# Message-passing kernel: second weight on its own semaphore, first transfers reordered, transposed sums added behind tiles 12 to 15

## Chip, cores and metric

One core of a Trainium2 chip. The metric is the device time of one execution in microseconds (us); the engines are TensorE (PE), VectorE (DVE), ScalarE (ACT), GpSimd (POOL) and SyncE (SP).

## What is computed

All data are float32. Two residual blocks follow each other on x, 1250 nodes of 512 values; the change lies in the first:

```python
h = layernorm(x)                                   # 1250 x 512
m = relu(concat([h[src], edge_attr]) @ W1.T + b1) @ W2.T + b2     # 41250 edges, sorted by dst
agg = segment_sum(m, dst)
gi, gh = agg @ W_ih.T + b_ih, h @ W_hh.T + b_hh    # gates: r, z, n of 512 each
h_new = (1 - z) * n + z * h
x = x + h + batchnorm(h_new)
x = x + gated_delta_rule_block(layernorm(x))       # second block: projections, decay, states, output
```

## The kernel before

The kernel is one program in which every engine's instructions are written out by hand in `build`; the order on an engine is the order of the text, and engines wait for each other through semaphores (`wait_ge`, `then_inc`). A DMA adds 16 to its semaphore when it has landed. Each engine that issues DMAs does so in its own order: SyncE and ScalarE plain ones, GpSimd the gathers.

Stage 1, node products (lines 251 to 257, 465 to 482, 694 to 717, 1043 to 1095). W1 is split: its part for h (`w1h`) is applied once to each node, not to each edge. Ten tiles of 128 nodes run through VectorE (statistics, `normalise`), TensorE (four transposes, `first_hidden_T`), ScalarE (`first_hidden_back`), TensorE (`node_product`, L707), VectorE (`node_product_out`, L1053, which adds b1) and SyncE, which stores the tile to `P_dram` (L256). TensorE's order is transposes of tile t + 1, then the product of tile t. SyncE loads the tiles of x and w2 first; ScalarE issues the loads of w1h, b1, the edge lists (`dsti`, `srci`), `padf` and `w1e`. SyncE then waits for each of the ten stored tiles in turn, and only after that comes to its edge loads. VectorE's work on the edge lists (L1075 to L1093) gives the start of each group of edges and the number of passes of the loop, which here is one.

Stage 2, the edge loop. 324 tiles of 128 edges, in 13 bodies of 24 tiles and one of 12. For each tile k GpSimd gathers the rows of `P_dram` by `src` (L405) into one of 12 slots; TensorE multiplies the edge attributes by `w1e` into one of four PSUM banks (`pre`, L731); VectorE adds the two (`add`, L1122), ScalarE applies relu (L492), and TensorE sums the rows by destination with a one-hot matrix into four column groups (`acc`, four tiles at a time, L744). A gather waits for the relu of the tile 12 before it, a `pre` for the add four tiles before it. SyncE loads the attributes, 12 tiles at a time (L262). In each body at tile 11 VectorE makes the one-hot matrix of the next one (`onehot`: comparison L1130, count L1134). The sums of a body are copied by ScalarE (`sums`, L499), transposed by TensorE (`fold`, L752 and L755, behind `pre` of tile 11 of the next body), and added by VectorE in four pieces to `accT` (`acc_add`, L1142), behind tiles 7 to 10 of the next body. The first of the four waits for the fold; the fold waits for the four pieces of the body before.

Stage 3. When all is added, VectorE raises `out_d` (L1159). SyncE then loads `wih` and `whh`, 3 MB each, over memory that the loop used. TensorE multiplies the sums by w2, with b2 in `rows` (L777, L779; 12 steps), and ScalarE copies the result; then come the gates (L800, L805) and all the rest, which the change doesn't touch. TensorE's wait ahead of the w2 product is line 770:

```python
pe.wait_ge(S["out_d"], 1)
pe.wait_ge(S["wih_in"], 48)      # w2, the row b2, and wih: 16 each
```

## Time and profile before

| | us |
|---|---|
| median of 3 runs | 1325.38 (1324.44 to 1326.93) |
| profiled execution | 1322.01 |
| its span in the profile | 1319.9 |
| node products end | 54.5 |
| first gather to last gather | 58.4 to 464.1 |
| edge loop over (`out_d`) | 478.8 |
| first product with w2 | 489.1 |
| TensorE busy over the span | 1165.1 (88%) |
| VectorE busy | 841.2 (64%) |
| ScalarE busy | 488.8 (37%) |
| GpSimd busy | 508.2 (39%) |

The times are the stages in order. Busy shares are means over stages with different limits, so each stage is read by itself. The granted clock of TensorE is 0.952 of full speed over the span; it has two levels, 1.0 (2.4 GHz) and 0.5 (1.2 GHz).

### The profile page before, as it was taken

What the parts mean: (1) busy time and instruction counts of PE and PEld (TensorE: products, weight loads), DVE (VectorE), ACT (ScalarE), POOL (GpSimd) and SP (SyncE); (2) the same over time, 40 slices, a digit from 0 to 9 for tenths busy, and PEclk for the clock granted to TensorE, in tenths of its full rate; (3) what the DMA queues carried; (4) which work ended last, traced back from release to release, by engine and by line L of the source; (5) the groups of instructions that cost most, each with busy time, mean ns of one, the idle gap of its engine ahead of it and who ended that gap; (6) DMA issues with size and microseconds to landing.
All of it is one profiled execution on the core that took longest, in us unless ns stands there. A gap on an engine that the chain in (4) does not pass through costs nothing.

```text
span 1319.9 us, 25750 instructions
## 1 busy us (share of the span) xinstructions
PE 1165.1 (88%) x8142; PEld 540.8 (41%) x8142; DVE 841.2 (64%) x1562; ACT 488.8 (37%) x1044; POOL 508.2 (39%) x655
## 2 busy tenths in 40 slices
PE   6799999999999949999999999987894088999978
PEld 3333333333333324444444555544341045555544
DVE  4466666666666610263544563599999967888886
ACT  1155545455555511122221334652211044555531
POOL 1277777777777700000000000355001056777720
PEclk9899999999999969999999989989897589999989
DMA  5388788888888750300000133268427343434401
GB/s 193 137 258 259 255 259 265 273 257 257 260 258 274 241 216 9 127 0 1 0 0 0 32 111 95 49 152 195 126 80 183 64 126 69 80 72 82 81 13 70
DMA packets 210898, 180.78 MB, mean 137 GB/s; under 512 B 146079, under 2 KB 171935, under 8 KB 210818
## 3 DMA queue, kind: packets, MB, share of 16 engines
q1 hardware_dynamic: 183650, 92.96, 25.8%
q0 software_dynamic: 25920, 84.96, 20.8%
q10 hardware_dynamic: 1248, 1.91, 0.4%
q8 instruction: 38, 0.62, 0.2%
q14 instruction: 42, 0.34, 0.1%
HBM read 150.50 MB, written 29.27 MB: 136 GB/s over the span
## 4 chain that ended last, share of the span: by engine, by line
PE 63%; DVE 15%; DMA 11%; issue 6%; ACT 2%; POOL 2%; DVEq 0%; SPq 0%; ACTq 0%; POOLq 0%
PE psum L731 12%; DMA arena<-P_scratch,arena 8%; PE psum L800 8%; PE psum L805 8%; DVE arena L1327 5%; PE psum L974 4%; PE psum L943 4%; PE psum L829 4%; PE psum L991 4%; PE psum L960 3%; PE psum L777 3%; PE psum L707 3%; PE psum L1035 3%; PE psum L744 3%; DVE accT L1329 2%
## 5 line engine op out<-in xcount | busy, mean ns | idle before, releaser
L405 POOL DMA_INDIRECT arena<-P_scratch,arena x324 | 308.3, 951 | 112.1 <-issue 84.7
L731 PE MATMUL psum<-arena 128*128 128x512 f32 x648 | 308.9, 617 | 20.8 <-DVE arena L1122 14.1
L1122 DVE TENSOR_TENSOR arena<-psum,arena 128x512 f32<-128x512 f32 x324 | 215.2, 688 | 96.6 <-DMA arena<-P_scratch,arena 50.9
L492 ACT ACTIVATE arena<-arena 128x512 f32<-128x512 f32 x324 | 201.9, 630 | 200.3 <-DVE arena L1122 192.6
L731 PEld LDWEIGHTS psum<-arena 128*128 128x128 f32 x648 | 114.0, 191 | 218.1 <-DVE arena L1122 113.8
L414 POOL TENSOR_TENSOR arena<-arena,fixed 128x256 f32<-128x256 f32 x20 | 13.7, 686 | 381.0 <-DMA arena<-GW_scratch 333.0
L829 PE MATMUL psum<-arena,hT 128*128 128x512 f32 x280 | 126.0, 609 | 5.4 <-ACT arena L616 5.4
L800 PE MATMUL psum<-arena 128*128 128x512 f32 x240 | 108.0, 593 | 0.6 <-ACT arena L511 0.6
L805 PE MATMUL psum<-arena,hT 128*128 128x512 f32 x240 | 107.9, 592 | 0.0
L943 PE MATMUL psum<-accT,arena 64*32 64x256 f32 x1280 | 54.9, 393 | 55.2 <-DVEq L1364 53.7
L426 POOL TENSOR_TENSOR arena<-accT,arena 128x512 f32<-128x512 f32 x79 | 82.3, 1042 | 40.6 <-DVEq L1364 38.3
L643 ACT ACTIVATE accT<-psum,arena 128x64 f32<-128x64 f32 x320 | 74.4, 315 | 41.6 <-PE psum L943 41.3
L744 PE MATMUL psum<-arena 128*32 128x512 f32 x648 | 86.3, 605 | 3.9 <-ACT arena L492 3.9
L829 PEld LDWEIGHTS psum<-arena,hT 128*128 128x128 f32 x280 | 54.2, 196 | 72.0 <-issue 66.2
L805 PEld LDWEIGHTS psum<-arena,hT 128*128 128x128 f32 x240 | 45.6, 190 | 57.4 <-issue 57.4
L800 PEld LDWEIGHTS psum<-arena 128*128 128x128 f32 x240 | 44.9, 190 | 54.4 <-issue 53.1
L652 ACT ACTIVATE arena<-psum 128x256 f32<-128x256 f32 x80 | 30.7, 384 | 92.8 <-DVE arena L1388 92.8
L974 PE MATMUL psum<-arena 32*64 32x256 f32 x632 | 53.3, 399 | 11.0 <-DVE arena L1388 6.8
L1175 DVE TENSOR_TENSOR arena<-psum,accT 128x1024 f32<-128x1024 f32 x10 | 12.2, 1225 | 78.8 <-PE psum L805 78.8
L438 POOL TENSOR_TENSOR arena<-accT 128x128 f32<-128x128 f32 x80 | 36.3, 454 | 60.8 <-ACT accT L643 35.2
L1142 DVE TENSOR_TENSOR accT<-accT,psum 128x160 f32 x56 | 18.0, 322 | 64.2 <-PE psum L755 58.2
L991 PEld LDWEIGHTS psum<-arena,accT 64*64 64x64 f32 x1280 | 43.8, 134 | 31.7 <-issue 31.7
(206 smaller groups left out, 1535.0 us busy)
## 6 DMA issues: line engine op xcount, KB each, us to landing
arena<-ea_T SPq DMA_DIRECT2D x27, 768.0 KB, 6.1
arena<-P_scratch,arena POOLq DMA_INDIRECT x324, 3.8
KV_scratch<-arena SPq DMA_DIRECT2D x20, 256.0 KB, 2.7
L_scratch<-arena SPq DMA_DIRECT2D x20, 256.0 KB, 3.5
A_scratch<-arena SPq DMA_DIRECT2D x20, 256.0 KB, 4.8
arena<-KV_scratch SPq DMA_DIRECT2D x80, 64.0 KB, 1.9
accT<-X_scratch SPq DMA_DIRECT2D x80, 64.0 KB, 2.1
accT<-A_scratch SPq DMA_DIRECT2D x80, 64.0 KB, 2.1
```

The source lines that it names most:

```text
L405: nc.gpsimd.indirect_dma_start(pg[:, k % PGN, :], None, P_dram, bass.IndirectOffsetOnAxis(ap=srci[:, k:k + 1], axis=0)).then_inc(landed[k ...
L426: nc.gpsimd.tensor_tensor(sdec4[:, :, hh], state4[:, :, hh], GamC[:, :, bass.ds(c, 1), hh * X:(hh + 1) * X].rearrange("p s c n -> p s (c n ...
L492: nc.scalar.activation(rl[:, k % RLN, :], pg[:, k % PGN, :], ACT.Relu).then_inc(S["relu_ok"], 1)
L731: nc.tensor.matmul(psum[:, k % RB, :], ea[:, k // LAST % 2, (k % LAST) * TP:(k % LAST + 1) * TP], a["w1e"], start=True, stop=True).then_in ...
L744: nc.tensor.matmul(psum[W * j:W * j + W, 4, :], oh[:, b % 2, k - b * BODY, :], rl[:, k % RLN, :], start=(u % GT == 0), stop=(u == last), s ...
L800: m = nc.tensor.matmul(psum[0:TP, q + g_, :], aggT[:, k, rows_], wih[:, k, g_ * D:(g_ + 1) * D], start=(k == 0), stop=(g_ == 2 and k == KC ...
L805: m = nc.tensor.matmul(psum[0:TP, q + g_ + (g_ == 2), :], hT[:, k, rows_], whh[:, k, g_ * D:(g_ + 1) * D], start=(g_ == 2 and k == 0), sto ...
L829: m = nc.tensor.matmul(psum[:, VRING[n % 4] if n >= 0 else proj_bank(m_), :], hT[:, k, t * 128:(t + 1) * 128], proj[w][:, k, :], start=(k ...
L943: m = nc.tensor.matmul(psum[at_:at_ + 32, 4 * hh + w_, 0:256], kqs[q][64 * h2:64 * h2 + 64, 2 * hh + s_, 1 - w_, :], state[64 * h2:64 * h2 ...
L974: m = nc.tensor.matmul(psum[64 * h2:64 * h2 + 64, 4 * hh + s_, 256:512], kvg[r // 2][rows_, r % 2, hh * 64:hh * 64 + 64], ups[rows_, hh * ...
L991: m = nc.tensor.matmul(psum[rows_, 4 * hh + 3, 0:64], abd[r // 2][rows_, r % 2, g_, :], usb[r % 2][rows_, g_ * 64:(g_ + 1) * 64], start=(e ...
L1122: nc.vector.tensor_tensor(pg[:, slot, :], psum[:, k % RB, :], pg[:, slot, :], ALU.add)\
```

## The change

It has these parts:

- w2 and the row b2 count on a new semaphore `w2_in`. TensorE waits for `w2_in` ahead of the w2 product, and for `wih_in` and `whh_in` ahead of the gates.
- All first loads are issued by SyncE: x tile 0, w1h, b1, x tiles 1 to 9, w1e, dst, src, padf, w2. `w1e` counts on `ids_in` (now 64), for which TensorE waits ahead of the edge loop.
- ScalarE issues the ten stores of node products: tile t - 3 behind its work on tile t, the last three at the end. SyncE goes straight on to the edge loads.
- VectorE takes the node product of tile t - 3, not t - 5, in its loop over t; tile 7 comes behind the group starts, tiles 8 and 9 at the end.
- The four `acc_add` of a body come behind tiles 12 to 15 of the next body instead of 7 to 10. The last body has only 12 tiles, so the four of body 12 come after the loop over tiles, ahead of the four of body 13.

```diff
--- before.py
+++ after.py
@@ -230,7 +230,7 @@
             *(f"tok_in{k}" for k in range(NT)), "w1_in", "ids_in", "consts", "dve", "pool", "ln_mv", "ln_std", "ln_h", "ln_T", "ln_hT",
             "P_mm", "P_sb", *(f"P_out{k}" for k in range(4)), "spans", "base_ok", "pass_ok", 
             "ea_in0", "ea_in1", "pre_mm", "pre_add", "acc_mm", "oh_ok", "sums_ok", "fold_mm", "acc_add",
-            "relu_ok", "out_d", "gather_go", "wih_in", "whh_in", "vec_in",
+            "relu_ok", "out_d", "gather_go", "w2_in", "wih_in", "whh_in", "vec_in",
             "agg_mm", "agg_sb", "gate_mm", "gate_rd", "rz_pre", "rz", "n_pre", "n_ok", "x1_ok",
             "wsm_in", "wk_in", "wq_in", "wvg_in", "cst_in", "z_mm", "z_ok", "sq_ok", "sq_rd", "kq_ok", "kqT_mm", "kqT_ok", "kt_st",
             "sm_mm", "ab_pre", "ab_ok", "gw_ok", "gw_in", "v_st0", "v_st1", "wo_ok",
@@ -250,10 +250,14 @@
         def _(sp):
             for t in range(NT):
                 sp.dma_start(xt[:, t, :], io["x"][t * TP:(t + 1) * TP, :]).then_inc(S[f"tok_in{t}"], 16)
-            sp.dma_start(w2, io["w2_T"].rearrange("(k p) n -> p k n", p=128)).then_inc(S["wih_in"], 16)
-            for t in range(NT):
-                sp.wait_ge(S["P_sb"], t + 1)
-                sp.dma_start(P_dram[t * TP:(t + 1) * TP, :], pw[:, t % 4, :]).then_inc(S[f"P_out{t % 4}"], 16)
+                if t == 0:
+                    sp.dma_start(w1h, io["w1h_T"].rearrange("(k p) n -> p k n", p=128)).then_inc(S["w1_in"], 16)
+                    sp.dma_start(a["b1"], io["b1"].to_broadcast([TP, D])).then_inc(S["w1_in"], 16)
+            sp.dma_start(a["w1e"], io["w1e_T"]).then_inc(S["ids_in"], 16)
+            sp.dma_start(dsti, io["dst_t"]).then_inc(S["ids_in"], 16)
+            sp.dma_start(srci, io["src_t"]).then_inc(S["ids_in"], 16)
+            sp.dma_start(a["padf"], io["padf"]).then_inc(S["ids_in"], 16)
+            sp.dma_start(w2, io["w2_T"].rearrange("(k p) n -> p k n", p=128)).then_inc(S["w2_in"], 16)
             n = passes(sp)
             with sp.Fori(0, n + 1) as p:
                 for b in range(2 * NB - 1):
@@ -261,7 +265,7 @@
                     sp.wait_ge(S["pre_mm"], p * ET + max(b + 1, 2) * LAST)
                     sp.dma_start(ea[:, b % 2, :], io["ea_T"][:, b * LAST * TP:(b + 1) * LAST * TP]).then_inc(S[f"ea_in{b % 2}"], 16)
 
-            sp.dma_start(rows[:, :], io["b2"]).then_inc(S["wih_in"], 16)
+            sp.dma_start(rows[:, :], io["b2"]).then_inc(S["w2_in"], 16)
             sp.wait_ge(S["out_d"], 1)
             sp.dma_start(wih, io["wih_T"].rearrange("(k p) n -> p k n", p=128)).then_inc(S["wih_in"], 16)
             sp.dma_start(whh, io["whh_T"].rearrange("(k p) n -> p k n", p=128)).then_inc(S["whh_in"], 16)
@@ -396,7 +400,7 @@
 
             for q in range(4):
                 pool.wait_ge(S[f"P_out{q}"], 16 * len(range(q, NT, 4)))
-            pool.wait_ge(S["ids_in"], 48)
+            pool.wait_ge(S["ids_in"], 64)
             with pool.Fori(0, n + 1) as p:
                 for k in range(ET):
 
@@ -462,12 +466,9 @@
 
         @block.scalar
         def _(act):
-            act.dma_start(w1h, io["w1h_T"].rearrange("(k p) n -> p k n", p=128)).then_inc(S["w1_in"], 16)
-            act.dma_start(a["b1"], io["b1"].to_broadcast([TP, D])).then_inc(S["w1_in"], 16)
-            act.dma_start(dsti, io["dst_t"]).then_inc(S["ids_in"], 16)
-            act.dma_start(srci, io["src_t"]).then_inc(S["ids_in"], 16)
-            act.dma_start(a["padf"], io["padf"]).then_inc(S["ids_in"], 16)
-            act.dma_start(a["w1e"], io["w1e_T"]).then_inc(S["w1_in"], 16)
+            def node_product_store(t):
+                act.wait_ge(S["P_sb"], t + 1)
+                act.dma_start(P_dram[t * TP:(t + 1) * TP, :], pw[:, t % 4, :]).then_inc(S[f"P_out{t % 4}"], 16)
 
             def first_hidden_back(t):
                 act.wait_ge(S["ln_T"], t + 1)
@@ -479,7 +480,11 @@
                 nc.scalar.activation(rstd[:, t:t + 1], rstd[:, t:t + 1], ACT.Sqrt).then_inc(S["ln_std"], 1)
                 if t >= 1:
                     first_hidden_back(t - 1)
+                if t >= 3:
+                    node_product_store(t - 3)
             first_hidden_back(NT - 1)
+            for t in range(NT - 3, NT):
+                node_product_store(t)
 
             act.sem_inc(S["relu_ok"], PGN)
             act.sem_inc(S["sums_ok"], 1)
@@ -713,13 +718,14 @@
                 if t + 1 < NT:
                     first_hidden_T(t + 1)
                 if t == 0:
-                    pe.wait_ge(S["w1_in"], 48)
+                    pe.wait_ge(S["w1_in"], 32)
                 node_product(t)
             pe.sem_inc(S["pre_mm"], 2 * LAST)
             pe.sem_inc(S["acc_mm"], RLN)
             pe.sem_inc(S["fold_mm"], 1)
             n = passes(pe)
             pe.wait_ge(S["P_sb"], NT)
+            pe.wait_ge(S["ids_in"], 64)
             with pe.Fori(0, n + 1) as p:
                 def pre(k):
 
@@ -767,7 +773,7 @@
 
 
             pe.wait_ge(S["out_d"], 1)
-            pe.wait_ge(S["wih_in"], 48)
+            pe.wait_ge(S["w2_in"], 32)
             for m_ in range(12):
                 c_, b_ = m_ // 3, m_ % 3
                 lo, hi = NR * b_ // 3, NR * (b_ + 1) // 3
@@ -788,6 +794,7 @@
 
 
             pe.wait_ge(S["agg_sb"], 12)
+            pe.wait_ge(S["wih_in"], 16)
             pe.wait_ge(S["whh_in"], 16)
             for t in range(NT):
                 if t >= 2:
@@ -1059,11 +1066,11 @@
                 nc.vector.tensor_scalar(rstd[:, t:t + 1], mv[:, t, 1:2], LN_EPS, None, ALU.add).then_inc(S["ln_mv"], 1)
                 if t:
                     normalise(t - 1)
-                if t >= 5:
-                    node_product_out(t - 5)
+                if t >= 3:
+                    node_product_out(t - 3)
             normalise(NT - 1)
 
-            v.wait_ge(S["ids_in"], 48)
+            v.wait_ge(S["ids_in"], 64)
             full = (NB - 1) * BODY
 
             def by_group(x):
@@ -1077,7 +1084,7 @@
             for name, x in (("start", rel), ("high", dstf)):
                 for out, in_ in zip(of_group(a[name]), by_group(x)):
                     nc.vector.tensor_reduce(out, in_, AX.X, ALU.max).then_inc(S["spans"], 1)
-            for t in range(5, 7):
+            for t in range(7, 8):
                 node_product_out(t)
             v.wait_ge(S["base_ok"], 2)
             st.then(nc.vector.tensor_tensor(a["high"], a["high"], a["base"], ALU.add))
@@ -1091,7 +1098,7 @@
 
             padded = dstf[:, ET - 5:ET:4]
             st.then(nc.vector.tensor_tensor(padded, padded, a["padf"], ALU.add))
-            for t in range(7, NT):
+            for t in range(8, NT):
                 node_product_out(t)
 
             v.sem_inc(S["pre_add"], RB)
@@ -1149,10 +1156,11 @@
                     add(k)
                     if k % BODY == 11 and b + 1 < NB:
                         onehot(b + 1)
-                    if b and k % BODY in (7, 8, 9, 10):
-                        acc_add(b - 1, k % BODY - 7)
-                for j in range(GB):
-                    acc_add(NB - 1, j)
+                    if b and 12 <= k % BODY < 12 + GB:
+                        acc_add(b - 1, k % BODY - 12)
+                for b in (NB - 2, NB - 1):
+                    for j in range(GB):
+                        acc_add(b, j)
             st = Steps(v, S["dve2"])
 
             v.wait_ge(S["acc_add"], n * G + (G + 1))
```

## Rows read from the trace of the kernel before

**Rows 1.** The chain of waits, 440 to 500 us: start us, us, what.
```profile
478.83 10.12 DMA arena<-wih_T
...
495.37 3.06 PE psum L777 x8
```

**Rows 2.** Timeline of TensorE, 486 to 502 us: start, us, engine, what [idle before <-releaser].
```profile
489.09 5.37 PE L777 MATMUL psum<-accT,arena 128*128 128x426 f32 x8 [13.70 <-DMA arena<-wih_T]
```

**Rows 3.** Timeline of GpSimd: the first and the last of 324 gathers.
```profile
58.35 1.40 POOL L405 DMA_INDIRECT arena<-P_scratch,arena  x1 [13.71 <-issue]
...
464.07 0.95 POOL L405 DMA_INDIRECT arena<-P_scratch,arena  x1 [0.30 <-issue]
```

**Rows 4.** The chain of waits, 455 to 470 us: TensorE in the edge loop.
```profile
462.16 1.00 PE psum L744 x8
463.15 3.63 PE psum L731 x8
466.79 0.22 PE psum L752 x2
467.01 0.45 PE psum L755 x4
```

**Rows 5.** Waits of TensorE, 60 to 480 us: us in total, times, longest.
```profile
PE psum L731 <- DVE arena L1122: 14.1, 28, 0.9
```

**Rows 6.** Busy time by stretch: us, PE, PEld, DVE, ACT, POOL, PEclk, DMA, GB/s.
```profile
30.00:40.00 10.00, 10.00 (x33) 4.97 (x32) 4.81 (x13) 1.50 (x5) 0.00 (x0) 1.00 0.21 79
```

**Rows 7.** The chain of waits, start of the kernel.
```profile
3.61 9.86 DMA arena<-w1e_T
```

**Rows 8.** Line L262, the edge loads: durations in ns, first and last start.
```profile
L262 SPq DMA_DIRECT2D arena<-ea_T x27: 327/328/431, 56.6 to 437.3; - x27
```

**Rows 9.** DMA issues: KB each, median us from issue to landing.
```profile
arena<-whh_T SPq DMA_DIRECT2D x1, 3072.0 KB, 17.2
```

**Rows 10.** Busy time in short stretches (PEclk is the third number from the right).
```profile
56.75:57.00 0.25, 0.00 (x0) 0.00 (x0) 0.20 (x2) 0.00 (x0) 0.00 (x0) 0.55 0.04 8
...
473.00:473.25 0.25, 0.25 (x4) 0.00 (x0) 0.00 (x0) 0.00 (x0) 0.00 (x0) 0.90 0.00 0
```

**Rows 11.** Timeline, start: transposes of tile 1, last node product added.
```profile
11.55 1.12 PE L699 MATMUL psum<-ident,ht 128*128 128x128 f32 x4 [0.61 <-DVE ht L1046]
...
54.49 0.69 DVE L1053 TENSOR_TENSOR arena<-psum,arena 128x512 f32<-128x512 f32 x1 [2.74 <-PE psum L707]
```

**Rows 12.** Timeline of all engines, 460 to 482 us: the loop's tail.
```profile
462.99 0.69 DVE L1122 TENSOR_TENSOR arena<-psum,arena 128x512 f32<-128x512 f32 x1 [0.69 <-DMA arena<-P_scratch,arena]
...
467.67 0.32 DVE L1142 TENSOR_TENSOR accT<-accT,psum 128x160 f32 x1 [3.99 <-PE psum L755]
...
472.31 1.11 PE L744 MATMUL psum<-arena 128*32 128x512 f32 x8 [3.87 <-ACT arena L492]
...
473.35 0.80 PE L752 MATMUL psum<-arena 128*128 128x128 f32 x2
...
475.61 0.32 DVE L1142 TENSOR_TENSOR accT<-accT,psum 128x160 f32 x1 [4.01 <-PE psum L755]
...
478.43 0.32 DVE L1142 TENSOR_TENSOR accT<-accT,psum 128x160 f32 x1 [0.50 <-DVE accT L1142]
```

**Rows 13.** Timeline: two one-hot comparisons (L1130) and the gathers beside them.
```profile
170.79 0.95 POOL L405 DMA_INDIRECT arena<-P_scratch,arena  x1 [0.30 <-ACT arena L492]
170.80 0.98 DVE L1130 TENSOR_TENSOR arena<-arena 128x768 f32<-128x768 f32 x1
...
291.64 0.95 DVE L1130 TENSOR_TENSOR arena<-arena 128x768 f32<-128x768 f32 x1
...
292.06 1.35 POOL L405 DMA_INDIRECT arena<-P_scratch,arena  x1 [0.30 <-issue]
```

**Rows 14.** Line L405, the gathers.
```profile
DMA to landing us min/median/max: 3.5/3.8/7.0
```

**Rows 15.** Line L256, the ten stores of node products.
```profile
DMA to landing us min/median/max: 2.0/2.0/4.0
```

## The prediction

> **What bounds the kernel now.** I read first the chain of waits around the places that the diff touches, then the engines' instructions in order of time. Three stretches matter.
>
> Behind the edge loop, VectorE's last sum and the signal that the loop is over come at 478.83 us. From there the chain runs through the load of wih for 10.12 us, and the first product with w2 starts at 489.09 us, after TensorE had been idle for 13.70 us [rows 1, 2]. That product reads w2, the row of b2 and accT, and not wih. It waits because w2, b2 and wih share one semaphore, of which 48 are wanted.
>
> In the edge loop TensorE looks nearly full, yet the engine without a gap is GpSimd. The first gather starts at 58.35 us and the last of 324 at 464.07 us [rows 3]: (464.07 - 58.35) / 323 = 1.256 us for each, where one takes 0.95 us and is followed by 0.30 us. None waits longer than that for a free slot. TensorE's own work is less: four tiles cost 3.63 + 1.00 us, and a body of 24 tiles has one fold of 0.22 + 0.45 us [rows 4], so 6 x 4.63 + 0.67 = 28.45 us against GpSimd's 24 x 1.256 = 30.14 us. So what TensorE loses behind VectorE's adds, 14.1 us in 28 waits [rows 5], lies mostly inside 13 x 1.69 us of slack. The loop ends with the last gather and what follows on it.
>
> Before the loop, TensorE is full with the node products: in 30 to 40 us it is busy for all 10.00 us, VectorE for 4.81 and ScalarE for 1.50 [rows 6]. The first product waits for the last transfer on ScalarE's queue, until 3.61 + 9.86 = 13.47 us [rows 7].
>
> **The change part by part.**
>
> Own semaphore for w2: w2 is issued in the first 10 us, as now, and b2 behind the last edge load, which is issued at 437.3 us [rows 8]. So the first product starts about 0.1 us after 478.83 instead of at 489.09: **-10.16 us**. What is late next? The gate products need wih and whh. Both transfers are issued as before, at the end of the loop, and whh lands 17.2 us later [rows 9], while the twelve steps with w2 take at least 12 x 3.06 = 37 us [rows 1]. The loads end some 20 us before they are wanted, so nothing is given back. The extra wait on TensorE ahead of the gates costs nothing under that cover. Without it the whole 10.16 us would return.
>
> TensorE's clock there: eight records took 5.37 us at first and 3.06 us later [rows 1, 2]; the granted clock had fallen to 0.50, the 1.2 GHz level. In the new kernel the pause before the product is some 3.3 us instead of 13.70. The clock fell some 2.3 us after the node products had ended (54.49 us, when VectorE takes the last), and 4.8 us after TensorE had stopped at 472.31 - 3.87 = 468.4 us [rows 10 to 12]. The pause of 3.3 us lies between them. I take the low clock (no gain), and keep -2.3 us as the other end.
>
> Loop tail: in the last, short body VectorE stops at tile 7, after the add of 462.99 us, and waits 3.99 us for the fold of the body before; tiles 8 to 11 come after it, between the four sums, and the last product waits for their relu until 472.31 us [rows 12]. The change puts those four sums behind the last tile. The add at 462.99 us waited for its own gather, which started 4 x 1.256 us before the last: 464.07 - 5.02 = 459.05, so 3.94 us from start to add. The last tile can then be added at 464.07 + 3.94 = 468.01 to 468.70 us. Four sums take 478.76 - 475.61 = 3.15 us [rows 12], so they end at 471.85. The last tile's relu and product (under 2 us, rows 4, 12) and the copy of the sums run beside them. The last fold must wait for the four sums and then takes between 1.0 us (0.67 in rows 4, and some handing over) and 475.61 - 473.35 = 2.26 us [rows 12]. Four more sums end at 476.0 to 477.3 us, against 478.76. **-2.1 us**, between -1.5 and -2.8.
>
> Sums behind tiles 12 to 15 in the full bodies: the wait for the fold, once in each body, goes from VectorE, since the fold follows tile 11 on TensorE. GpSimd doesn't run faster for it, and TensorE is not the bound: 0. But VectorE then reaches the one-hot comparison (L1130) at another moment, and this moment has a price. A gather that started 0.42 us into the comparison took 1.35 us instead of 0.95; one that had started 0.01 us before it took 0.95 [rows 13]. The comparison runs 0.95 us, and the delayed gather ends 0.82 us after it. So the loss is the comparison's end minus the gather's start, minus 0.13: from 0 to 0.8 us each. Before, all 13 cost about 1.5 us together: 405.72 us from first to last gather, less 323 x 1.25 = 403.75 and the 0.45 us that the first was longer [rows 3]. After, VectorE follows the landings: the gather of tile 11 starts at 0, the add begins at 3.94 and ends at 4.62, the comparison runs until 5.57, and the fourth gather behind starts at 5.02: loss 0.42 us. The median landing of 3.8 us [rows 14] gives 0.3. With 0.3 for 13 bodies, 3.9 - 1.5 = **+2.4 us**; the ends are -1.5 (the comparison always falls between) and +9 (0.8 each), of which I count on no more than 6, as landings differ.
> The Trainium skill, SBUF — State Buffer, "Who interferes with whom", says that VectorE and GpSimd share one port pair under an exclusive lock, held for a whole instruction. The two gathers agree in kind; the loss is taken from them.
>
> First transfers: all go on SyncE's queue, x tile 0, w1h, b1, then x tile 1. The first product no longer waits for w1e, but it stands behind the transposes of tile 1, which end at 11.55 + 1.12 = 12.67 us [rows 11]. If x tile 1 lands as before that is -0.8 us, and all later products move with it. Now 1.3 MB stand ahead of it in one queue; a landing 0.8 us late takes everything, 0.6 us early adds it. I take -0.7, from 0 to -1.5. VectorE's outs come two tiles earlier and ScalarE issues ten stores (SyncE's issues took 0.33 to 0.43 us each, rows 8; I take 0.5); per tile of some 4 us (ten from 13.47 to 54.49) they have 2.0 and 3.4 us free [rows 6], and the transposes of the next tile are only wanted at the end of the product in progress. 0. If this cover were gone, each of ten tiles would grow by the excess.
>
> Start of the loop: SyncE no longer sits behind the stores, so both edge loads are issued about 53.5 us instead of at 56.6 us [rows 8]. TensorE starts its loop some 3 us earlier. That buys nothing, for the gathers set the pace, and they need the last store. Its path was: add until 54.49 + 0.69 = 55.18, issue right behind it, landing 2.0 us later, first gather at 58.35 [rows 3, 11, 15]. It now starts 0.7 us earlier, but runs against 1.5 MB of edge loads. No row shows a store in such company; a gather that meets them lands in up to 7.0 instead of 3.8 us [rows 14]. So its price lies between 0 and 3.2 us; I take 1.5, nearer to the middle, as the store is no bigger than a gather. With the -0.7 the gathers start 0.8 us later: **+0.8 us**, between -1.5 and +2.5.
> The Trainium skill, DMA: Bandwidth & Descriptors, "Queues, rings and completion order", has each DMA engine go round between the queues a packet at a time. By that the small packets of the store get the smaller share beside the edge loads, which lies on the same side as my choice.
>
> Sum: -10.2 - 2.1 + 2.4 + 0.8 = **-9.1 us**. The profiled run took 1322.0 us with a span of 1319.9; it would take 1312.9. It was 3.4 us below the median of 1325.38, so the median goes to **1316.3 us**.
>
> **The rivals.**
> A, the clock stays high over the short pause: 2.3 us more, 1314.0 us. For it: the drop 4.8 us after a stop. Against it: the one after 2.3 us.
> B, the gathers aren't hurt: the comparison falls between their starts and the store passes the edge loads. Then -10.2 - 2.1 - 1.0 - 0.7 = -14.0, 1311.4 us. For it: before, the comparisons lost only 1.5 us in all. Against it: the landing of 3.8 to 3.94 us puts them into a gather.
> C, slower: comparison, count and four sums now form one block on VectorE, about 2.4 us and then four pairs of 1.0 us. TensorE's own way to tile 12's bank is 0.67 + 1.0 + 3.7 + 1.0 = 6.4 us [rows 4], the block's is 3.4. Should the bank come free only 9 us after tile 11, TensorE would stall 2.6 us a body, 0.9 beyond its slack of 1.69, and 13 bodies would take the 12 us and turn the whole into a loss: 1328.0 us. Every 0.1 us beyond costs 1.3. The rows speak against it.
> D, the wait for w2 is not what held the product (it needs something else that comes with the loads): the 10.2 us stay, about 1326.5 us.
>
> **How the numbers follow.** Forecast 64%, A 14%, B 15%, C 3%, D 4%. The forecast's own range is 1313 to 1320 (tail, comparisons and start at their ends, not all at once). With A and B the range is 1310.5 to 1320. Within 0.2% (about what a measurement can tell from no change) means above 1322.7: D. So faster 0.93, same 0.04, slower 0.03.
>
> **What would show it.** TensorE's idle before the first product with w2 at some 3.5 us instead of 13.70, ended by VectorE. VectorE adding the last four tiles at 1.25 us intervals. First gather at about 59 us, and several gathers of 1.2 to 1.4 us right behind L1130. No long wait of VectorE's sums for the fold. TensorE's idle in the loop ended by gathers or adds, with the loop no shorter. Wrong, if the loop gets shorter than 405 us from first to last gather, if the gates wait for whh, or if the first product with w2 starts at the upper clock.

## The result and the profile after

The changed kernel took 1309.32 us (median of 4 runs, 1307.96 to 1312.36) beside 1324.91 us for the kernel before: ratio 0.9882, 95% interval 0.9861 to 0.9902. It is 15.6 us faster where 9.1 us were forecast, and the median lies 1.2 us below the range. The profiled execution took 1312.36 us with a span of 1310.5 us, the slowest of its four, while that of before, 1322.01 us, lay 3.4 us under the median that the forecast started from. So the two traces differ by only 9.4 us of span. The changed kernel's traced execution lay 3.0 us above its median and that of before 2.9 us under its own (1324.91 us); these offsets and the 9.7 us between the two executions are the 15.6 us.

The page's first part: span, then busy us (share) xinstructions.

```profile
span 1310.5 us, 25739 instructions
...
PE 1166.9 (89%) x8142; PEld 540.3 (41%) x8142; DVE 845.4 (65%) x1562; ACT 488.7 (37%) x1044; POOL 510.3 (39%) x655
```

No engine has noticeably less to do than before (TensorE 1165.1, VectorE 841.2, ScalarE 488.8 and GpSimd 508.2 us); what went is waiting. Line numbers are 4 to 8 higher after the change: the w2 product is L783 (before L777), the add L1129, the four sums L1149, the comparison L1137, the gather L409.

The start of the product with w2, timeline: start, us, engine, what [idle before <-releaser].

```profile
478.67 0.40 SPq L270 DMA_DIRECT2D arena<-wih_T  x1
478.69 6.04 PE L783 MATMUL psum<-accT,arena 128*128 128x426 f32 x8 [3.12 <-DVEq L1167]
...
485.57 3.13 PE L783 MATMUL psum<-accT,arena 128*128 128x427 f32 x8
```

It answers [rows 1, 2]: TensorE's idle is 3.12 us, ended by VectorE's signal, where it was 13.70 us, ended by the load of wih. wih is issued 0.02 us before the product starts and holds nothing up. But the first eight records take 6.04 us, at the low clock, instead of 5.37. The clock had fallen before this pause began: at 474.3 us, while TensorE was at its last fold. Busy time by stretch (columns as in [rows 6]):

```profile
474.50:475.50 1.00, 1.00 (x6) 0.67 (x4) 0.00 (x0) 0.00 (x0) 0.00 (x0) 0.50 0.00 0
```

The loop's tail, timeline, against [rows 12]:

```profile
470.29 0.69 DVE L1129 TENSOR_TENSOR arena<-psum,arena 128x512 f32<-128x512 f32 x1 [0.92 <-DMA arena<-P_scratch,arena]
...
471.20 0.32 DVE L1149 TENSOR_TENSOR accT<-accT,psum 128x160 f32 x1 [0.23 <-issue]
...
471.69 1.07 PE L750 MATMUL psum<-arena 128*32 128x512 f32 x8 [2.12 <-ACT arena L497]
...
474.12 0.60 PE L758 MATMUL psum<-arena 128*128 128x128 f32 x2 [1.36 <-DVE accT L1149]
...
475.80 0.32 DVE L1149 TENSOR_TENSOR accT<-accT,psum 128x160 f32 x1 [1.81 <-PE psum L761]
...
478.26 0.32 DVE L1149 TENSOR_TENSOR accT<-accT,psum 128x160 f32 x1 [0.50 <-DVE accT L1149]
```

The last tile is added at 470.29 us, as its gather lands; the four sums of the body before follow it, the last fold waits 1.36 us for them, and the final sums run from 475.80 to 478.58 us.

The comparison beside GpSimd and the last gather, timeline, against [rows 3, 13]:

```profile
228.84 0.95 DVE L1137 TENSOR_TENSOR arena<-arena 128x768 f32<-128x768 f32 x1
...
228.99 1.63 POOL L409 DMA_INDIRECT arena<-P_scratch,arena  x1 [0.30 <-ACT arena L497]
...
465.98 0.95 POOL L409 DMA_INDIRECT arena<-P_scratch,arena  x1 [0.30 <-issue]
```

The comparison from 228.84 us on stretches the gather that started 0.15 us later to 1.63 us. First to last gather is 465.98 - 58.12 = 407.86 us, 2.1 more than before. Twelve gathers were stretched, by 3.6 us together; before it had been seven, by 1.4 us.

Waits between 60 and 478 us: us in total, times, longest.

```profile
DVE arena L1129 <- DMA arena<-P_scratch,arena: 128.6, 158, 3.8
...
DVE accT L1149 <- PE psum L761: 1.8, 1, 1.8
...
PE psum L737 <- DVE arena L1129: 19.1, 26, 3.9
```

VectorE's waits for the fold are down from 58.2 us in 14 (the same view of before) to 1.8 us in one, and it waits for gathers instead. TensorE's waits for VectorE, 14.1 us in [rows 5], grew to 19.1 us; as GpSimd sets the pace, that costs nothing, as it had cost nothing before.

The start, timeline, against [rows 3, 8, 11]:

```profile
10.29 0.69 DVE L1064 BATCH_NORM_STATS2 stats<-xt 128x6 f32<-128x512 f32 x1 [5.70 <-DMA xt<-x]
...
13.76 1.11 PE L704 MATMUL psum<-ident,ht 128*128 128x128 f32 x4 [0.49 <-DVE ht L1053]
...
14.66 4.74 PE L712 MATMUL psum<-arena,hT 128*128 128x512 f32 x8
...
49.32 0.81 SPq L266 DMA_DIRECT2D arena<-ea_T  x2
...
53.86 0.69 DVE L1060 TENSOR_TENSOR arena<-psum,arena 128x512 f32<-128x512 f32 x1 [2.69 <-PE psum L712]
...
54.89 3.70 PE L737 MATMUL psum<-arena 128*128 128x512 f32 x8 [1.07 <-DVE arena L1060]
...
58.12 1.30 POOL L409 DMA_INDIRECT arena<-P_scratch,arena  x1 [10.82 <-issue]
```

x tile 1 is only worked on at 10.29 us, behind w1h and b1. The transposes of tile 1 end at 14.87 us, not 12.67, and the first product starts later than the 13.5 us of before. Yet the last product is taken at 53.86 us (before 54.49), since its first eight records took 4.74 us where they had taken 6.52. They follow each other every 0.85 us at first and every 0.43 us later, and the step to 0.43 comes at 17.1 us instead of 19.4: the low clock ended sooner. The edge loads go out at 49.32 us, 4.5 us before the last product ends, and TensorE starts its loop at 54.89 us instead of 61.07. The first gather comes 0.23 us earlier.

What SyncE waited for ahead of the edge loads, and where TensorE's sequencer (the part that reads its instructions ahead of the engine) was by then, from the waits of SyncE and the instructions of L246, 40 to 60 us:

```profile
SPq L246 <- DVE arena L1093: 37.6, 1, 37.6
...
L246 PEldq TENSOR_LOAD <-arena x1: 626/626/626, 48.2 to 48.2; - x1
```

SyncE waited for VectorE's number of passes (L1093), which came at 48.2 us. TensorE's sequencer reads the same number at 48.2 us, so it had by then gone past the count `pre_mm`, which stands in front of that in its text and behind all node products. The last of these products ends only at 53.82 us.

### The profile page after: what moved, and what is told of

It is laid out like the page before. It is cut to its first block, busy times and chain, and to the rows that moved or that the text cites. A ratio compares the mean times of both kernels' runs of the same rounds, so it can differ in the third digit from the quotient of the medians.

```text
span 1310.5 us, 25739 instructions
## 1 busy us (share of the span) xinstructions
PE 1166.9 (89%) x8142; PEld 540.3 (41%) x8142; DVE 845.4 (65%) x1562; ACT 488.7 (37%) x1044; POOL 510.3 (39%) x655
## 4 chain that ended last, share of the span: by engine, by line
PE 55%; DVE 15%; DMA 13%; issue 10%; POOL 3%; ACT 2%; DVEq 1%; SPq 0%; POOLq 0%; ACTq 0%
DMA arena<-P_scratch,arena 11%; PE psum L807 8%; PE psum L812 8%; PE psum L737 5%; DVE arena L1335 5%; PE psum L981 4%; PE psum L950 4%; PE psum L836 4%; PE psum L998 4%; POOL arena L409 3%; PE psum L967 3%; PE psum L783 3%; PE psum L1042 3%; PE psum L712 3%; DVE accT L1337 2%
## 5 line engine op out<-in xcount | busy, mean ns | idle before, releaser
L409 POOL DMA_INDIRECT arena<-P_scratch,arena x324 | 310.4, 958 | 109.2 <-issue 88.8
L737 PE MATMUL psum<-arena 128*128 128x512 f32 x648 | 312.0, 617 | 20.7 <-DVE arena L1129 19.1
L1129 DVE TENSOR_TENSOR arena<-psum,arena 128x512 f32<-128x512 f32 x324 | 218.3, 690 | 147.5 <-DMA arena<-P_scratch,arena 128.6
L981 PE MATMUL psum<-arena 32*64 32x256 f32 x632 | 53.3, 399 | 10.6 <-DVE arena L1396 6.6
L442 POOL TENSOR_TENSOR arena<-accT 128x128 f32<-128x128 f32 x80 | 36.4, 455 | 61.1 <-ACT accT L648 34.7
L998 PE MATMUL psum<-arena,accT 64*64 64x64 f32 x1280 | 54.9, 224 | 2.3 <-issue 2.3
```

The lines of the kernel that those rows point to most:

```text
L409: nc.gpsimd.indirect_dma_start(pg[:, k % PGN, :], None, P_dram, bass.IndirectOffsetOnAxis(ap=srci[:, k:k + 1], axis=0)).then_inc(landed[k ...
L737: nc.tensor.matmul(psum[:, k % RB, :], ea[:, k // LAST % 2, (k % LAST) * TP:(k % LAST + 1) * TP], a["w1e"], start=True, stop=True).then_in ...
L981: m = nc.tensor.matmul(psum[64 * h2:64 * h2 + 64, 4 * hh + s_, 256:512], kvg[r // 2][rows_, r % 2, hh * 64:hh * 64 + 64], ups[rows_, hh * ...
L998: m = nc.tensor.matmul(psum[rows_, 4 * hh + 3, 0:64], abd[r // 2][rows_, r % 2, g_, :], usb[r % 2][rows_, g_ * 64:(g_ + 1) * 64], start=(e ...
L1129: nc.vector.tensor_tensor(pg[:, slot, :], psum[:, k % RB, :], pg[:, slot, :], ALU.add)\
```

## The experiments

The runs came in three sets of four; the kernels of a set ran on one chip beside the kernel before. The stretches that the experiments are read by, each from the one profiled execution of the kernel (us; "sums" is the last of the four-piece sums, "gates" TensorE's first gate product):

| kernel | first gather | to last gather | to last sum | to gates | to end |
|---|---|---|---|---|---|
| before | 58.35 | 405.72 | 14.69 | 60.9 | 780.2 |
| before_again | 57.79 | 405.71 | 16.81 | 61.3 | 780.0 |
| w2_own_semaphore | 57.74 | 407.93 | 14.68 | 50.9 | 782.4 |
| transfers_alone | 57.43 | 406.46 | 15.53 | 61.1 | 782.3 |
| sums_back | 57.55 | 406.09 | 15.53 | 51.0 | 783.2 |
| sums_moved_alone | 58.45 | 406.64 | 12.41 | 61.9 | 782.6 |
| changed | 58.12 | 407.86 | 12.61 | 51.4 | 780.5 |
| after_again | 56.30 | 407.29 | 12.48 | 51.5 | 783.1 |
| edge_loads_late | 57.75 | 407.04 | 12.60 | 50.4 | 782.5 |
| x_tiles_first | 56.23 | 407.64 | 12.92 | 51.5 | 780.9 |
| comparison_in_quarters | 58.69 | 404.31 | 13.36 | 51.4 | 782.9 |
| x_first_and_quarters | 57.30 | 404.46 | 13.30 | 51.0 | 783.2 |
| busy_through_tail | 57.23 | 404.23 | 12.33 | 48.4 | 779.2 |
| before_in_quarters | 57.26 | 404.72 | 14.69 | 60.9 | 783.3 |

**The two kernels again.** The question was whether the traces or the medians are to be believed.

> The kernel before, unchanged, against itself: how far one execution lies from the next. Theory 1 (the two profiled executions were chance draws; the parts are worth what their traces show, -9.4 us of span): ratio 1.000, single executions from 1322 to 1327 us, and in this second trace the 13 one-hot comparisons delay the gathers by another amount than the 1.5 us of the first. Rival (the first trace was typical and the times are steady): the same 1.5 us again and an execution within 1 us of 1322.

1325.09 us (11 runs, 1322.83 to 1327.88), ratio 1.0004 (0.9993 to 1.0016). Theory 1 holds on the scatter; the comparisons cost nearly the same, 1.6 us. What differed was the tail, 16.81 us. There the last product with the one-hot matrix ran at the low clock (timeline of before_again; 1.11 us in [rows 12]):

```profile
473.02 1.94 PE L744 MATMUL psum<-arena 128*32 128x512 f32 x8 [3.87 <-ACT arena L492]
```

> The changed kernel again. Theory 1 (its profiled execution, 1312.4 us, was a slow draw, because the comparisons delayed the gathers by 3.6 us in it): median about 1309 us, and a trace of about that time has a shorter stretch from first to last gather than 407.9 us. Rival (the parts are worth -9.4 us and the gap to the median lies in the times of before): 1315 to 1316 us.

1311.72 us (4 runs, 1310.56 to 1312.79), ratio 0.9898 (0.9883 to 0.9913), between the two expectations. The trace of it (GpSimd's first and last gather) is shorter by 0.6 us in the loop and starts 1.8 us earlier, yet takes 1312.41 us: 2.6 us more fall behind the gates, in code that the change doesn't touch. (Over all kernels that stretch goes in the main with the time that TensorE's 6522 records take in it: 672.1 us where it is 779.2 us long, 678.7 us where it is 783.3.)

```profile
56.30 1.30 POOL L409 DMA_INDIRECT arena<-P_scratch,arena  x1 [10.71 <-issue]
...
463.59 0.94 POOL L409 DMA_INDIRECT arena<-P_scratch,arena  x1 [0.30 <-issue]
```

With both sets the changed kernel has eight runs with a median of 1310.8 us, against medians of 1324.6 to 1324.9 us before: -13.9 us. Its single runs scatter by 1.8 us (standard deviation), so the 1309.3 us of the first set is probably a low draw. Against all eight runs the forecast is off by about 5 us, not 6.5.

**Each part alone.**

```diff
-            pe.wait_ge(S["wih_in"], 48)
+            pe.wait_ge(S["w2_in"], 32)
...
             pe.wait_ge(S["agg_sb"], 12)
+            pe.wait_ge(S["wih_in"], 16)
             pe.wait_ge(S["whh_in"], 16)
```

> The kernel before with only the new semaphore for w2 and b2, and the later waits for wih and whh. My sum: the first product with w2 starts 10.2 us earlier; -10 us, or ratio 0.9925, a little less if the clock needs longer to rise. Rival (something else held the product, or the loads hold up the gates instead): within 2 us of before.

1313.97 us, ratio 0.9913 (0.9898 to 0.9927): -11.5 us by the ratio, with 10.2 inside the interval. Last sum to gates fell from 60.9 or 61.3 to 50.9 us. The rival falls.

```diff
-                    if b and k % BODY in (7, 8, 9, 10):
-                        acc_add(b - 1, k % BODY - 7)
-                for j in range(GB):
-                    acc_add(NB - 1, j)
+                    if b and 12 <= k % BODY < 12 + GB:
+                        acc_add(b - 1, k % BODY - 12)
+                for b in (NB - 2, NB - 1):
+                    for j in range(GB):
+                        acc_add(b, j)
```

> The kernel before with only the four sums moved behind tiles 12 to 15 and, for the last full body, behind the loop. My sum: tail -2.1 us, delays of the gathers by the comparison +2.4 us: together about 0, ratio 1.000. Rival 1 (the comparison costs no more than before): -2 to -3.5 us. Rival 2 (what TensorE lost behind VectorE's adds, 14 us, comes back as well): -8 us or more, with a stretch from first to last gather under 402 us.

1323.57 us, ratio 0.9991 (0.9981 to 1.0001): -1.2 us, between my sum and rival 1, and telling neither apart for certain. The trace has both terms: the tail 2.3 us shorter than before, the loop 0.9 us longer. Rival 2 falls: the stretch is 406.6 us, not under 402, so what TensorE waits behind VectorE's adds was worth nothing.

transfers_alone is the changed kernel with the w2 product waiting for wih again, and the sums behind tiles 7 to 10.

```diff
             pe.wait_ge(S["w2_in"], 32)
+            pe.wait_ge(S["wih_in"], 16)
```

> The changed kernel without its other two parts: first loads on one queue, stores by ScalarE, but the w2 product waits for wih as before and the four sums stand behind tiles 7 to 10. Left for this part after -10.7 us for w2 and -1.2 us for the sums: the first gather starts 0.2 to 2 us earlier than the 57.8 to 58.4 us of before, because the edge loads are issued at 49 us and are down when the last store goes out. Theory 1: -1 to -2 us, ratio 0.999. Rival (my forecast: the store meets the edge loads): +0.8 us, ratio 1.0006, first gather at 59 us.

1324.02 us, ratio 0.9990 (0.9978 to 1.0002): no difference that can be told for certain, but the first gather came at 57.43 us, not 59.

sums_back is the changed kernel with the diff of the sums read backwards.

> The changed kernel with the four sums back behind tiles 7 to 10, so w2 and the transfers alone. Theory 1 (the parts add up): 1 us slower than the changed kernel; from last gather to last sum 14.7 us or more instead of 12.5 us. Rival (in the changed kernel TensorE starts 6 us earlier, which makes the stall of VectorE for the fold harmless or the moved sums worth more): equal, or 3 us and more slower.

1313.95 us, ratio 0.9920 (0.9902 to 0.9937): 4.6 and 2.2 us slower than the changed kernel's two results and 3.2 us slower than all eight runs together, so nearer to the rival than to the 1 us of theory 1. The interval overlaps that of after_again. The tail is back at 15.53 us. The three parts alone add up to -11.5 - 1.2 - 1.3 = -14.0 us, as measured for the whole. But w2 and the transfers together gave 10.6 us where the two alone give 12.8. Differences of 2 us are at the edge of what these runs tell, so it isn't shown that the parts simply add.

**The price of the comparison.**

```diff
+                    if 8 <= k % BODY < 12 and b + 1 < NB:
+                        compare(b + 1, k % BODY - 8)      # 6 of the 24 tiles
-                    if k % BODY == 11 and b + 1 < NB:
-                        onehot(b + 1)
+                    if k % BODY == 11 and b + 1 < NB:
+                        count(b + 1)
```

> The changed kernel with each one-hot comparison cut into four of 6 tiles, one behind each of tiles 8 to 11; the count stays behind tile 11. Theory 1 (a gather that starts inside a comparison ends 0.82 us behind it): a piece of 0.25 us can delay a gather by 0.12 us at most, so the stretch from first to last gather falls from 407.3 to 407.9 us to 404.5 to 405.5 us, the gathers over 0.97 us nearly vanish, and the time falls by 2 to 3 us. Rival (the long gathers come from something else near tile 11, as the count): stretch and time as in the changed kernel.

GpSimd's first and last gather in comparison_in_quarters:

```profile
58.69 1.30 POOL L409 DMA_INDIRECT arena<-P_scratch,arena  x1 [10.86 <-issue]
...
463.00 0.95 POOL L409 DMA_INDIRECT arena<-P_scratch,arena  x1 [0.31 <-issue]
```

404.31 us for the stretch, and one gather over 0.97 us (0.98). For the gathers theory 1 holds: the count, an instruction of 1.45 us at the same place, delays nothing, though 15 gathers start during it; the comparison does. The pieces take 0.35 us, not 0.25, and follow the same law: in the four kernels with quarters one or two, at most three gathers each were stretched by a piece and ended 0.81 or 0.82 us behind it, the longest after 1.15 us (VectorE and GpSimd in before_in_quarters, timeline):

```profile
289.17 0.35 DVE L1133 TENSOR_TENSOR arena<-arena 128x192 f32<-128x192 f32 x1
...
289.19 1.15 POOL L405 DMA_INDIRECT arena<-P_scratch,arena  x1 [0.30 <-ACT arena L492]
```

The time, 1309.88 us, ratio 0.9888 (0.9870 to 0.9906), is only 0.9 us below the changed kernel's 1310.8, where 2 to 3 us were expected; its own trace had the latest first gather of all (58.69 us). By the time alone the two can't be told apart.

> The kernel before with only the comparison in quarters. It measures what whole comparisons cost before. Read from the one trace that my forecast had: 1.4 us (stretch of gathers 405.7 us). From five traces with the sums behind tiles 7 to 10: 2.2 us on average, from 1.4 to 3.8. So: stretch 404.3 us, and 1.5 to 2.5 us less than before, ratio 0.9985. Rival: the pieces between the sums cost VectorE more than they save, ratio 1.000 or above.

The same edit on the kernel before: 1321.86 us, ratio 0.9980 (0.9969 to 0.9992), -2.7 us, stretch 404.72 us. The interval is -1.1 to -4.1 us, so the time alone doesn't exclude the 1.4 us of the trace that I had. With the five traces, 2.2 us on average, it is likely that whole comparisons cost the kernel before more than that.

**The start.**

```diff
             for t in range(NT):
                 sp.dma_start(xt[:, t, :], ...)
-                if t == 0:
+                if t == 2:
                     sp.dma_start(w1h, ...)
                     sp.dma_start(a["b1"], ...)
```

> The changed kernel with w1h and b1 behind x tile 2 instead of x tile 0. In the changed kernel x tile 1 is added up at 10.29 us instead of 7.96, since 1.3 MB stand ahead of it. Theory 1 (the landing of tiles 1 and 2 sets the first product): the transposes of tile 1 come 2 us earlier, the first product at 12 to 13 us, and all is 1 to 2 us shorter than the changed kernel. Rival (w1h then lands later by as much, or the clock rises at the same moment anyway): the first product no earlier than 13.4 us, time equal within 1 us.

The first product in x_tiles_first, timeline:

```profile
11.08 3.78 PE L712 MATMUL psum<-arena,hT 128*128 128x512 f32 x4 [0.65 <-DMA arena<-b]
```

It starts at 11.08 us, 2.4 to 3.6 us earlier, and the kernel takes 1309.19 us, ratio 0.9878 (0.9859 to 0.9897), 1.6 us below the changed kernel's eight runs, with an interval that overlaps theirs. Theory 1 holds for the product, which comes even earlier than expected; the time is not told from the changed kernel's. The first gather, at 56.23 us, is 1.9 and 0.1 us earlier than in the two traces of the changed kernel, so it gained less than the product.

```diff
             n = passes(sp)
+            sp.wait_ge(S["P_sb"], NT)
             with sp.Fori(0, n + 1) as p:
```

> The changed kernel, but SyncE waits for the last node product before its edge loads, so that these and the last store go out together at 53 to 54 us. That is the case which my forecast had assumed. If the store suffers from the edge loads: the first gather comes 5 to 7 us behind the last add's start instead of 4.2, and the time is 1 to 3 us longer than the changed kernel's. If it doesn't: 4.2 us and equal.

The last add, the edge loads and the first gather in edge_loads_late, timeline:

```profile
53.45 0.69 DVE L1061 TENSOR_TENSOR arena<-psum,arena 128x512 f32<-128x512 f32 x1 [2.68 <-PE psum L713]
...
54.32 0.81 SPq L267 DMA_DIRECT2D arena<-ea_T  x2
...
57.75 1.30 POOL L410 DMA_INDIRECT arena<-P_scratch,arena  x1 [10.84 <-issue]
```

4.30 us from add to gather, as without the edit (4.26 us), and 1311.58 us, ratio 0.9901 (0.9885 to 0.9916): equal. The last store, issued 0.15 us ahead of the edge loads, landed in 2.4 us (2.0 before). So the edit didn't quite make the case of the forecast, in which the loads go out first.

That case is in the traces all the same, one store earlier. In the eight kernels whose edge loads go out early, the store of tile 8 is issued 1.9 us behind the first of them and lands 5.0 to 7.7 us later, where it took 2.0 us in edge_loads_late. The last store follows 3.4 us behind it in the same queue and lands 0.5 to 0.6 us behind it, and the gathers wait for both. How long the two stores took in the changed kernel (the last 2.4, that of tile 8 5.1 us) and in busy_through_tail, a version described below (4.8 and 7.7 us), from the views of line L471, 51 to 56 and 47 to 52 us:

```profile
DMA to landing us min/median/max: 2.4/3.8/5.1
...
DMA to landing us min/median/max: 4.8/6.3/7.7
```

In the changed kernel that costs 0.4 us. In x_first_and_quarters (5.56 us from add to gather) and busy_through_tail (6.69 us) it costs 1.7 and 2.8 us, though the add comes 4.5 us behind the edge loads in all three. In the latter, timeline and, in the last row, busy time of 53 to 56 us:

```profile
46.01 1.32 SPq L266 DMA_DIRECT2D arena<-ea_T  x2
...
50.54 0.69 DVE L1068 TENSOR_TENSOR arena<-psum,arena 128x512 f32<-128x512 f32 x1 [2.69 <-PE psum L712]
...
57.23 1.30 POOL L409 DMA_INDIRECT arena<-P_scratch,arena  x1 [13.26 <-issue]
...
53.00:56.00 3.00, 2.26 (x6) 0.72 (x4) 2.77 (x8) 0.00 (x0) 0.00 (x0) 1.00 0.07 27
```

From 53 to 56 us the 16 DMA engines are busy for 0.07 of the time, about as much as one of them makes up, and move 27 GB/s, while the gathers still wait for the stores. In the changed kernel they were busy for 0.93 and more from 52 to 56 us. So here a small rest of the stores came late; why is open.

**Two versions further.**

> The changed kernel with both: w1h and b1 behind x tile 2, and the comparison in quarters. If the two add up: first product at 11 to 12 us, first gather at 56 to 57, stretch of gathers 404.3 us, so 3 to 4 us less than the changed kernel: ratio about 0.987, 1307 us. Rival (the start is given back at the store of the last tile): as the quarters alone, 1310 us.

1310.72 us (5 runs, 1304.66 to 1311.05), ratio 0.9878 (0.9858 to 0.9897). The time doesn't decide: the median is the rival's, the ratio nearly the other's. In the trace the rival is nearer: the stretch is 404.46 us, but the first gather at 57.30 us came 5.6 us behind the last add, and most of the early product was given back there.

```diff
+                def keep_busy(n):
+                    for _ in range(n):
+                        nc.tensor.matmul(psum[:, 5, :], ident[:, :], hT[:, 0, 0:512], start=True, stop=True, skip_group_check=True)
...
                     acc(u)
+                    if u >= ET // GB - 2:
+                        keep_busy(2 if u == ET // GB - 2 else 1)
                 fold(NB - 1)
+                keep_busy(3)
```

> The same, and TensorE fills its pauses at the end of the loop with six extra products into an unused bank: two behind the fourth-last tile, one behind the last, three behind the last fold. Theory (the clock falls because TensorE stands still in the tail): the granted clock stays at 1.0 from 470 us through the first product with w2, its first eight records take 3.1 us instead of 6.0, the last fold 0.7 us less: 2.5 to 3.5 us shorter than the kernel without. Rival (the extra products delay the last real ones by as much): equal or slower by up to 1 us.

TensorE in x_first_and_quarters, timeline and busy time of 470 to 473 us (columns as in [rows 6]):

```profile
475.16 5.68 PE L783 MATMUL psum<-accT,arena 128*128 128x426 f32 x8 [3.12 <-DVEq L1180]
...
470.00:473.00 3.00, 1.64 (x6) 1.25 (x6) 0.60 (x2) 0.38 (x1) 0.00 (x0) 0.50 0.00 0
```

and in busy_through_tail:

```profile
470.61 2.74 PE L767 MATMUL psum<-hT,ident 128*128 128x512 f32 x6
...
473.90 3.13 PE L791 MATMUL psum<-accT,arena 128*128 128x426 f32 x8 [0.55 <-DVEq L1188]
...
470.00:473.00 3.00, 3.00 (x12) 1.57 (x12) 0.97 (x3) 0.00 (x0) 0.00 (x0) 1.00 0.00 0
```

The extra products leave a pause of 0.55 us, the granted clock is 1.00 instead of 0.50, and eight records take 3.13 us instead of 5.68. The tail is 1.0 us shorter, the stretch to the gates 2.5 us. The time is 1303.97 us (5 runs, 1303.24 to 1304.48), ratio 0.9843 (0.9830 to 0.9856), 20.8 us below before and the best of all. Below x_first_and_quarters it is 6.8 us by the medians and 4.6 by the ratios, more than the 3.5 us that tail and first product give in the traces. The trace has another 4.0 us less behind the gates (779.2 against 783.2), where TensorE's same 6522 records take 672.1 us instead of 677.0 (busy time behind the gates, x_first_and_quarters and then busy_through_tail):

```profile
526.05:1309.20 783.15, 676.99 (x6522) 359.99 (x6522) 553.92 (x1076) 265.33 (x673) 192.50 (x320) 0.94 0.32 76
...
522.24:1301.40 779.16, 672.14 (x6522) 357.55 (x6522) 553.56 (x1076) 264.87 (x673) 192.47 (x320) 0.94 0.32 77
```

Other kernels come within 1 us of that by chance (780.0 to 783.3 us). But all five runs of this one are short and have a granted clock of 0.957 to 0.962, against 0.952 to 0.955, so it may not be chance here. That the edit does it isn't shown.

## Why the prediction was right or wrong

The w2 wait and the tail were right. The sum failed in two terms, the comparison's +2.4 us, which measured +0.9, and the start's +0.8 us, which measured -0.3; and it was carried from one trace to the medians. -9.1 us was forecast, -15.6 measured in the first set and -13.9 over all eight runs. By the terms of the sum, with means over the traces of the table that share the part in question:

| term | forecast | first pair of traces | means |
|---|---|---|---|
| w2 no longer waits for wih (last sum to gates) | -10.2 | -9.6 | 61.2 to 51.1: -10.1 |
| tail (last gather to last sum) | -2.1 | -2.1 | 15.3 to 12.8: -2.5 |
| comparison (first to last gather) | +2.4 | +2.1 | 406.4 to 407.3: +0.9 |
| start (first gather) | +0.8 | -0.2 | 57.9 to 57.6: -0.3 |
| sum | -9.1 | -9.7 | -12.0 |

**The w2 wait**: right, and nothing was late behind it; the gates waited for neither load. That the product would run at the low clock was right as well, and rival A fell. The reason given for it was not: the prediction weighed the pause of 3.3 us ahead of the product, but the clock fell at 474.3 us, 1.2 us before this pause began. TensorE had stood still for 2.12 and 1.36 us in the tail by then. The busy kernel showed both the 2.5 us that the low clock costs and that they can be had.

**The tail**: the mechanism was right to the row. It is worth more on average. Of the five traces with whole comparisons and the sums behind tiles 7 to 10, three (before_again, transfers_alone, sums_back) have the last one-hot product at the low clock, 1.93 or 1.94 us instead of 1.1, and these have tails of 15.5 to 16.8 us, the other two of 14.7. The one trace behind the prediction was of the second kind.

**The comparison** was the step of which the size failed most. The law of the loss, read from two gathers, held: in the ten traces with whole comparisons 104 gathers that started inside one were stretched, and each ended 0.81 to 0.83 us behind it. With the quarters the loss is nearly gone. But both numbers in "3.9 - 1.5" were off. After the change the five traces with whole comparisons have 2.4 to 3.6 us, 3.1 on average, as landings scatter. And 1.5 us before was one draw from traces that gave 1.4, 1.6, 1.9, 2.2 and 3.8 us. I took the phase of one execution for a property of the kernel. On that pair of traces the term itself came out (+2.1), which was luck; by the time, sums_moved_alone gave -1.2 us where tail and comparison had been put at +0.3.

**The start** failed in the step "both edge loads are issued about 53.5 us". The loads need two things, the number of passes from VectorE and a count that TensorE raises behind its products in the text. TensorE's sequencer had raised it by 48.2 us, 5.6 us before the last product ended, so the number of passes decided, and the loads went out at 49.32 us. The store that met them was that of tile 8, which took 5.1 us instead of 2.0; the last one, on which the gathers wait, landed in 2.4 us. So the 1.5 us of contention came out as 0.4 (4.26 against 3.86 us from add to gather), and the start as -0.2 us in the first pair of traces and -0.3 on average. The "-0.7 us, from 0 to -1.5" for the products came out at -0.6, by another way: x tile 1 landed 2.3 us later, as the prediction had put as a risk, and the low clock of the first product ended sooner. That the two came to the forecast's number together was luck.

**The range.** The low end, 1310.5 us, left no room for a median of four runs with a scatter of 1.8 us, nor for a before that was itself uncertain: the kernel's own trace lay 3.4 us below its median. The rivals were added to the forecast one at a time, where three small terms went the same way. About 2 us of the 13.9 stand in no term, and the stretch behind the gates doesn't hold them: it has a mean of 781.7 us in the five traces in which the w2 product waits for wih and of 782.3 us in the eight others without the extra products. But the traced executions of those eight lie 1.5 us above the medians of their kernels on average, all eight of them above, and the five lie 0.5 us below theirs. So the traces show 2 us less of a gain than the medians have; why is open.

**The rivals.** C and D fell: VectorE held up TensorE for 19.1 us in the whole loop, but no gather began more than 0.31 us after the one before had ended, and the 10 us did go. B had foretold -14.0 us, the measured size, but not for its reasons: the comparisons hurt the gathers more than before and not less (3.1 us against 2.2 on average), and the store paid 0.4 us. In the traces the two terms came out at +0.9 and -0.3 us instead of its -1.0 and -0.7; its number was met only by the tail's -2.5 and the 2 us that stand in no term.

## What to carry to other kernels

Weights that one stage needs shouldn't share a semaphore with those of the next: read which load ended the wait, and ask whether the waiting instruction reads it. Where an engine paces a loop without a gap, look at what stretches its single instructions, since the idle time of the others is worth nothing; here a cut of one VectorE instruction into four took nearly all of the stretching away. And before a term is taken as the difference of two sizes that depend on how two engines' phases fall, such as a stretched gather, it needs more than one execution, or a range that says so.

## What the runs showed of the hardware

A float32 comparison with two operands in SBUF on VectorE (128x768, 0.95 us) stretched an indirect gather that GpSimd had begun during it, from 0.95 up to 1.69 us (1.71 in transfers_alone), which then ended 0.81 to 0.83 us behind it, in 104 cases of ten traces. A gather that had begun before the comparison was not stretched. Pieces of 0.35 us did the same, rarely and by 0.2 us at most; a reduction of 1.45 us with one operand did not. The Trainium skill, SBUF — State Buffer, "Who interferes with whom", has VectorE operations with two SBUF inputs contend with GpSimd instructions that read SBUF, and the traces agree.

A semaphore increment that stands behind TensorE's matmuls in its text was passed 5.6 us or more before the last of them had ended (48.2 against 53.82 us in the changed kernel).

A 256 KB store issued 1.9 us behind 1.5 MB of loads on another engine's queue landed in 5.0 to 7.7 us (eight traces), one issued 0.15 us ahead of them in 2.4 us, one without them in 2.0.

In the tail, six extra products kept the granted clock at 1.00 where it otherwise stood at 0.50, and the next eight records took 3.13 us instead of 5.68.
